# W2's transposes and splits moved into layer 0's FFN blocks 8 to 15, on one Trainium2 core

## The chip, the core and the metric

The kernel runs on one core of one Trainium2 chip. The metric is device microseconds from the start to the end of one execution; lower is better. The core has TensorE (PE, with its weight loads shown apart as PEld), VectorE (DVE), ScalarE (ACT), GpSimd (POOL) and the queue of SyncE (SP), which here only issues DMAs. Each works through its own instructions in order and waits on semaphores that the others raise.

## The reference

x has 32 sequences of 64 positions of 1024 numbers. Two layers run, each adding its result to x. Layer 0 puts x through a long convolution per position (two lengths per sequence) and then through a linear map whose weight is decoded from an 8 bit code by one of two tables, chosen per row. Layer 1 is what the change touches:

```
X  = x after layer 0                       (2048 rows x 1024)
h  = X @ W1.T + b1 + 2 * lora(X)           W1 = L1_cond_W, b1 = L1_cond_b, lora by sequence id
H  = h @ W2.T + b2                         W2 = L1_ffn_W
z  = h @ A                                 A  = L1_ffn_A (32 columns)
out = X + H + delta(z, H)                  a softmax gate over 8 experts
```

Everything is float32.

## The kernel before, in words

Layer 1 is folded: the kernel never forms h. It computes the product of W2 and W1 (called M here, 1024 x 1024, with 40 more columns for A and the gate), and multiplies X by it. For that W2 must lie transposed in memory, and since these products run in the type fp32r, each operand is split into two parts, hi (a copy in fp32r, made by ACT) and lo (value minus hi, made by DVE), and each product is three matmuls: hi with hi, hi with lo, lo with hi (`triple`). The constant b1 turns into W2 times b1, one number per output column; the kernel calls this the bias product (`biasc`).

The stretch that matters has three parts, in PE's order.

**Layer 0's FFN blocks** (line 964 on). The rows are sorted so that each block of 128 needs one weight; there are NB = 17 blocks, numbered 0 to 16. Block j is two halves of 512 output columns, each of eight float32 matmuls (k = 0 to 7) into PSUM bank 2(j % 2) + half. After k = 3 of the second half PE transposes the rows of block j + 1 (`y_columns`, eight transposes of 128 x 128 into banks 4 and 5), and ACT copies them out (line 727). DVE adds the residual to each half (line 1338); POOL gathers the residual rows (line 592), adds the bias (line 600) and scatters the sums to memory (line 608). SP loads the rows of a block two blocks ahead (line 389), beside it one 512 KB tile of W2 in each of blocks 1 to 8 (line 395) and pieces of lora_A (line 398). After block 8 PE makes one small product for the gate's bias (line 982). In each of the last eight blocks, and after them for the last, DVE multiplies one W2 tile by b1 into a scratch tile (line 1349) and sums it (line 1351).

**The transposes of W2** (line 989 on). After block 16, PE transposes W2's eight tiles, two groups of four transposes for each, into banks 4 to 7; ACT writes the hi part (line 752) and DVE the lo part (line 1367). The first tiles of W1 are loaded by SP once W2's first tiles are transposed and all bias products are made (lines 409 and 410), since they land over W2's rows; ACT and DVE split them (lines 747 and 1360). The extra 40 columns are split at lines 733 and 1371.

**The products M** (line 1008 on). There are NW = 12 tiles i, eight of W1 and four of lora_B, each of three column chunks (356, 356 and 352 columns) of 24 matmuls, in banks 3(i % 2) + c. Every tile waits for `lo_done`, and tile 0 also for the last additions of layer 0 (`l0_done`) and for all of W2's parts (`w2t_done`). ACT and DVE take each finished chunk out. SP loads the W1 tile i + 3 when tile i's split has been made; ahead of W1's tile 3 stand on SP's queue the loads of lora_A (line 426), the first three row tiles of layer 1, which wait for the last scatter (line 432), and the store of the bias products (line 462).

Of the kernel before, what the change touches and what calls it, by code (L numbers as in the profile page):

```python
# [25 lines left out]
F32 = mybir.dt.float32  # L26
# [5 lines left out]
ALU = mybir.AluOpType  # L32
# [61 lines left out]
def build_kernel(nc, a, out):  # L94
# [12 lines left out]
    with ctx:  # L107
# [106 lines left out]
        gb_t = act_f[R1_:2 * R1_, KC * T:KC * T + NT * GC].rearrange("p (t g) -> p t g", g=GC)  # L214
        b1_row, junk2 = act_f[:, 0:L], act_f[:, L:2 * L]
        w2_raw = [w2[:, L * n:L * n + L] for n in range(KC)]
# [83 lines left out]
        def _(sp):  # L300
# [84 lines left out]
            for j in range(NB):  # L385
                if j >= 2:
                    sp.wait_ge(yt_full, 2 * j - 2)
                    sp.wait_ge(tok_kept, j - 1)
                sp.dma_start(y_in[j % 2], slots[j]).then_inc(y_rows_in[j % 2], 16)
                if j == 1:  # L390
                    sp.wait_ge(types_done, 1)
                    sp.wait_ge(mux[3], 12 * NQ + 1)
                    sp.dma_start(b1_row, a["L1_cond_b"].partition_broadcast(P)).then_inc(b1_in, 16)
                if 1 <= j <= KC:
                    sp.dma_start(w2_raw[j - 1], a["L1_ffn_W"][P * (j - 1):P * j, :]).then_inc(w2_in, 16)
                for n in range(max(0, 2 * j - 2), 2 * j):
                    who = one_id(n)
                    sp.dma_start(la_store[n // 4, :, :, R0 * (n % 4):R0 * (n % 4) + R0],
                                 lora_a[bass.ds(who, 1)].rearrange("n p k r -> (n p) k r")).then_inc(la_put, 16)
# [6 lines left out]
            def weight_tile(i):  # L406

                if i < 3:
                    sp.wait_ge(w2_full, 2 * i + 2)
                    sp.wait_ge(bias_done, KC)  # L410
                else:
                    sp.wait_ge(lo_done, i - 2)
# [82 lines left out]
        def _(pl):  # L495
# [107 lines left out]
            for j in range(NB + 1):  # L603
# [6 lines left out]
                if j < NB:  # L610
                    add_bias(j)
            pl.wait_ge(w2_full, 2 * KC)
            for i in range(2):
# [5 lines left out]
        def _(ac):  # L619
# [98 lines left out]


            ac.wait_ge(mux[3], 12 * NQ + 1)  # L720
            ac.wait_ge(unit_done, 12 * NQ + 6)
            for j in range(NB):
                for b in range(2):
                    ac.wait_ge(yt_full, 2 * j + b + 1)
                    if j >= 2:
                        ac.wait_ge(l0_full, 2 * j - 2)
                    ac.activation(y_t[j % 2][:, 4 * b:4 * b + 4], ps[:, 4 + b].rearrange("p (k t) -> p k t", k=4),  # L727
                                  ACT.Copy).then_inc(yt_done, 1)


            ac.wait_ge(bias_done, KC)
            ac.wait_ge(aw_done, 2)
            ac.activation(w2t_hi[:, :, L:MW], aw[:, :, :], ACT.Copy).then_inc(g_hi, 1)

            def weight_hi(i):

                ac.wait_ge(raw_in[i % 3], sum(16 if n < KC else 128 for n in range(i % 3, i + 1, 3)))
                if i == 0:
                    ac.wait_ge(yt_full, 2 * NB)
                if i == 1:  # L740
                    ac.wait_ge(l0_done, 2 * NB)
                if i == 2:
                    for n in range(2):
                        ac.wait_ge(x1_scat[n], 16 * ((NB + 1 - n) // 2))
                if i >= 3:
                    ac.wait_ge(m_full, products_done(i - 3))
                ac.activation(x_hi[i % 3], raw[i % 3], ACT.Copy).then_inc(hi_done, 1)

            for n in range(KC):
                for b in range(2):  # L750
                    ac.wait_ge(w2_full, 2 * n + b + 1)
                    ac.activation(w2t_hi[:, 4 * b:4 * b + 4, P * n:P * n + P],
                                  ps[:, 4 + 2 * (n % 2) + b].rearrange("p (k o) -> p k o", k=4), ACT.Copy
                                  ).then_inc(w2_hi, 1)
                if n == 5:
                    weight_hi(0)
            weight_hi(1)
            weight_hi(2)
            ac.wait_ge(zw_made, 2)
            for i in range(KC):  # L760
                for c, (lo, hi) in enumerate(M_CHUNKS):
                    bank = 3 * (i % 2) + c
                    ac.wait_ge(m_full, 3 * i + c + 1)
# [6 lines left out]
            for i in range(KC, NW):  # L770
                for c, (lo, hi) in enumerate(M_CHUNKS):
                    bank = 3 * (i % 2) + c
                    ac.wait_ge(m_full, 3 * i + c + 1)
# [59 lines left out]
        def _(pe):  # L833
# [117 lines left out]
            def y_columns(j):  # L951

                pe.wait_ge(y_rows_in[j % 2], 16 * (j // 2) + 16)
                for b in range(2):
# [5 lines left out]
                    mm.then_inc(yt_full, 1)  # L960

            y_columns(0)
            pe.wait_ge(types_done, 1)
            for j in range(NB):
                kind = pe.value_load(block_type[0:1, j:j + 1], min_val=0, max_val=1)
                pe.wait_ge(yt_done, 2 * j + 2)
                for half in range(2):
# [3 lines left out]
                    for k in range(KC):  # L971
# [3 lines left out]
                        if half and k == 3 and j + 1 < NB:  # L975
                            y_columns(j + 1)
                    mm.then_inc(l0_full, 1)
                if j == KC:
                    pe.wait_ge(bias_in, 48)
# [4 lines left out]
                    mm.then_inc(zb_full, 1)  # L984

            pe.wait_ge(yt_done, 2 * NB)
            pe.wait_ge(zb_done, 1)
            pe.wait_ge(w2_in, 16 * KC)
            for n in range(KC):
                for b in range(2):  # L990
                    if n >= 2:
                        pe.wait_ge(w2t_done, 2 * n + b - 3)
                    for k in range(4):
                        mm = pe.transpose(ps[:, 4 + 2 * (n % 2) + b, P * k:P * k + P],
                                          w2_raw[n][:, P * (4 * b + k):P * (4 * b + k) + P], ident)
                    mm.then_inc(w2_full, 1)


# [6 lines left out]

            pe.wait_ge(l0_done, 2 * NB)
            pe.wait_ge(w2t_done, 2 * KC + 1)
            for i in range(NW):
                pe.wait_ge(lo_done, i + 1)
                for c, (lo, hi) in enumerate(M_CHUNKS):  # L1010
# [4 lines left out]
                    for k in range(KC):  # L1015
                        mm = triple(ps[:, 3 * (i % 2) + c, 0:hi - lo], (x_hi[i % 3], x_lo[i % 3]), k, (w2t_hi, w2t_lo),
                                    lo, hi, k == 0, k == KC - 1)
# [108 lines left out]
        def _(ve):  # L1126
# [192 lines left out]
            with ve.Fori(1, NQ - 1) as q:  # L1319
# [10 lines left out]
            ve.tensor_scalar(block_type[0:1, :], sc[0:1, S_BLK:S_BLK + NB], n_high[0:1, :], None, ALU.is_lt  # L1330
                             ).then_inc(types_done, 1)
            for j in range(NB):
                ve.wait_ge(biased, j + 1)
                if j >= 2:
                    ve.wait_ge(x1_scat[j % 2], 16 * (j // 2))
                for half in range(2):
                    ve.wait_ge(l0_full, 2 * j + half + 1)
                    ve.tensor_tensor(x1_new[j % 2][:, TC * half:TC * half + TC], ps[:, 2 * (j % 2) + half, :],  # L1338
                                     x_res[j % 2][:, TC * half:TC * half + TC], ALU.add).then_inc(l0_done, 1)
                if j >= NB - KC:  # L1340
                    n = j - (NB - KC)
                    if n == 0:
                        ve.wait_ge(w2_in, 16 * KC)
                        ve.wait_ge(b1_in, 16)
                        ve.wait_ge(zb_full, 1)
                        ve.tensor_tensor(zbias, ps[0:GC, 6, 0:1], zbias, ALU.add).then_inc(zb_done, 1)
                    if n:
                        ve.wait_ge(bias_done, n)
                    ve.tensor_tensor(junk2, w2_raw[n], b1_row, ALU.mult).then_inc(junk_made, 1)
                    ve.wait_ge(junk_made, n + 1)  # L1350
                    ve.tensor_reduce(biasc[:, n:n + 1], junk2, AX.X, ALU.add).then_inc(bias_done, 1)
            ve.wait_ge(bias_done, KC)
# [3 lines left out]

            def weight_lo(i):

                ve.wait_ge(hi_done, i + 1)
                ve.tensor_tensor(x_lo[i % 3], raw[i % 3], x_hi[i % 3].bitcast(F32), ALU.subtract).then_inc(lo_done, 1)  # L1360

            ve.wait_ge(g_hi, 1)
            for n in range(KC):
                for b in range(2):
                    ve.wait_ge(w2_hi, 2 * n + b + 1)
                    at = (slice(None), slice(4 * b, 4 * b + 4), slice(P * n, P * n + P))
                    ve.tensor_tensor(w2t_lo[at], ps[:, 4 + 2 * (n % 2) + b].rearrange("p (k o) -> p k o", k=4),
                                     w2t_hi[at].bitcast(F32), ALU.subtract).then_inc(w2t_done, 1)
                if n == 5:
                    weight_lo(0)  # L1370
            ve.tensor_tensor(w2t_lo[:, :, L:MW], aw[:, :, :], w2t_hi[:, :, L:MW].bitcast(F32), ALU.subtract).then_inc(w2t_done, 1)  # L1371
            weight_lo(1)
            weight_lo(2)
            for i in range(KC):
                for c, (lo, hi) in enumerate(M_CHUNKS):
                    hi = min(hi, L)
                    ve.wait_ge(m_hi, 3 * i + c + 1)
                    ve.tensor_tensor(mt_lo[:, i, lo:hi], ps[:, 3 * (i % 2) + c, 0:hi - lo], mt_hi[:, i, lo:hi].bitcast(F32),
                                     ALU.subtract).then_inc(m_free, 1)
# [97 lines left out]
```

## Time and profile before

| | us |
|---|---|
| median of three runs | 1238.8 (1236.7 to 1240.56) |
| the profiled execution | 1238.22 |
| its span, first to last instruction | 1236.2 |
| PE busy | 1049.1 (85%) |
| DVE busy | 564.6 (46%) |
| POOL busy | 305.4 (25%) |
| ACT busy | 254.9 (21%) |
| mean granted TensorE clock | 0.967 of full |

The page gives for each engine the time in which it was executing, the span in forty slices, and the chain of work that ended last: followed back from the last instruction, at each step, to what released it. A change moves the time when it moves a member of this chain. The granted clock is that of TensorE alone, as a share of 2.4 GHz, so 0.5 is its lower level of 1.2 GHz.

### The profile page before, as it was taken

How to read it: one execution, taken by the hardware profiler on the slowest of the kernel's cores; microseconds unless marked ns; L12 is line 12 of the kernel's file. 1: busy time of each engine (PE TensorE's matmuls, PEld its weight loads, DVE VectorE, ACT ScalarE, POOL GpSimd, SP SyncE). 2: the span in 40 equal slices, each digit the busy share in tenths (PEclk: the TensorE clock that was granted, in tenths of full speed). 3: DMA queues.
4: the chain of work that ended last, by engine and by line, in shares of the span. 5: the costliest groups of instructions: out<-in, count | busy, mean ns of one | idle time of the engine just before them, and what ended most of it. 6: DMA issues, size and time to landing. Idle time of an engine off the chain costs nothing.

```text
span 1236.2 us, 22516 instructions
## 1 busy us (share of the span) xinstructions
PE 1049.1 (85%) x7798; PEld 742.7 (60%) x7798; DVE 564.6 (46%) x1259; ACT 254.9 (21%) x684; POOL 305.4 (25%) x261
## 2 busy tenths in 40 slices
PE   0004898888988988959999999889999789999998
PEld 0003566665666665634444444489999668677776
DVE  5984788888888888820000122342210012311211
ACT  3294122222221222210010000132121430101000
POOL 6732434433343433422222333210000000000000
PEclk9997999999999999979999999989999898999999
DMA  5123555655555555365454443282401540332221
GB/s 121 55 89 98 139 161 175 177 168 156 167 173 171 170 156 161 102 185 159 146 148 126 113 114 93 73 173 42 47 20 66 186 158 1 100 115 92 98 94 51
DMA packets 181046, 149.53 MB, mean 121 GB/s; under 512 B 117021, under 2 KB 145181, under 8 KB 180872
## 3 DMA queue, kind: packets, MB, share of 16 engines
q1 hardware_dynamic: 167672, 121.57, 35.3%
q0 software_dynamic: 7472, 26.88, 6.4%
q10 hardware_dynamic: 5856, 0.44, 0.3%
q8 instruction: 32, 0.52, 0.2%
q14 instruction: 14, 0.11, 0.0%
HBM read 117.27 MB, written 33.68 MB: 122 GB/s over the span
## 4 chain that ended last, share of the span: by engine, by line
PE 77%; DVE 9%; ACT 5%; issue 5%; DMA 2%; ACTq 1%; DVEq 0%; SPq 0%; POOL 0%; POOLq 0%
PE ps L1002 26%; PE ps L972 19%; PE ps L878 13%; PE ps L894 10%; DVE ps L1274 2%; PE ps L1039 2%; PE ps L1095 2%; PE ps L958 1%; ACT w L662 1%; ACT w L669 1%; DVE act L1290 1%; DVE w L1164 1%; DVE w L1166 1%; PE ps L1027 1%; PE ps L887 1%
## 5 line engine op out<-in xcount | busy, mean ns | idle before, releaser
L878 PE MATMUL ps<-ruv,act 128*128 128x136 bf16 x3072 | 217.1, 229 | 43.0 <-ACT w L685 42.7
L878 PEld LDWEIGHTS ps<-ruv,act 128*128 128x128 bf16 x3072 | 194.2, 101 | 94.0 <-ACT w L685 57.4
L1274 DVE COPY_PREDICATED ps<-w,ps 128x384 f32<-128x384 uint8 (+7 forms) x768 | 210.0, 325 | 71.7 <-PE ps L878 63.6
L972 PE MATMUL ps<-w,act 128*128 x544 | 238.3, 596 | 0.9 <-ACT act L727 0.8
L1002 PE MATMUL ps<-mt,xs 128*128 128x512 f32 x768 | 184.3, 399 | 0.0
L972 PEld LDWEIGHTS ps<-w,act 128*128 128x128 f32 x544 | 102.6, 191 | 123.9 <-issue 123.9
L1002 PEld LDWEIGHTS ps<-mt,xs 128*128 128x128 f32 x768 | 144.7, 189 | 36.5 <-issue 7.4
L561 POOL TENSOR_TENSOR ruv<-w,cst 128x408 bf16<-128x408 bf16 x128 | 117.7, 941 | 152.5 <-PE ps L878 112.7
L894 PE MATMUL ps<-ruv,w 128*32 128x512 f32 (+3 forms) x1536 | 142.1, 496 | 11.8 <-DMA ruv<-k_pad 11.8
L1002 PE MATMUL ps<-w2t,xs 128*128 128x356 f32 (+1 forms) x864 | 141.5, 326 | 3.3 <-DVE w2t L1371 3.3
L1002 PEld LDWEIGHTS ps<-w2t,xs 128*128 128x128 f32 x864 | 141.3, 189 | 3.5 <-issue 3.5
L685 ACT ACTIVATE w<-ps 128x48 f32 (+3 forms) x384 | 59.9, 207 | 319.0 <-DVE ps L1274 319.0
L1338 DVE TENSOR_TENSOR ruv<-ps,ruv 128x512 f32<-128x512 f32 x34 | 23.5, 692 | 221.6 <-PE ps L972 221.6
L1308 DVE TENSOR_SCALAR act<-act,cst 128x2048 bf16<-128x2048 uint8 x62 | 107.6, 1735 | 0.0
L894 PEld LDWEIGHTS ps<-ruv,w 128*32 128x32 f32 x1536 | 42.0, 109 | 71.3 <-issue 57.1
L854 PE MATMUL ps<-identb,w 128*128 128x128 bf16 x64 | 7.7, 267 | 71.5 <-ACT w L669 71.5
L1394 DVE TENSOR_TENSOR xs<-act,xs 128x1024 fp32r<-128x1024 f32 x16 | 19.6, 1224 | 102.0 <-ACT xs L807 101.8
L727 ACT ACTIVATE act<-ps 128x512 f32<-128x512 f32 x34 | 18.6, 594 | 229.5 <-PE ps L958 229.5
L608 POOL DMA_INDIRECT x_rows<-ruv,tok x17 | 22.7, 1338 | 163.6 <-DVE ruv L1338 163.6
L854 PEld LDWEIGHTS ps<-identb,w 128*128 128x128 bf16 x64 | 5.8, 121 | 73.3 <-issue 60.6
L545 POOL DMA_INDIRECT sorted_rows<-act,slot x16 | 16.1, 1004 | 126.5 <-DVE slot L1245 126.5
L1388 DVE TENSOR_TENSOR w<-ps,act 32x128 f32<-32x128 f32 x16 | 4.6, 290 | 87.0 <-PE ps L1039 86.7
(200 smaller groups left out, 832.3 us busy)
## 6 DMA issues: line engine op xcount, KB each, us to landing
ruv<-k_pad SPq DMA_DIRECT2D x128, 256.0 KB, 3.7
act<-code_lo SPq DMA_DIRECT2D x128, 128.0 KB
act<-x_rows SPq DMA_DIRECT2D x32, 512.0 KB, 4.2
ruv<-sorted_rows SPq DMA_DIRECT2D x17, 520.0 KB, 3.6
w<-in_x SPq DMA_DIRECT2D x64, 128.0 KB, 4.2
out_rows<-act SPq DMA_DIRECT2D x16, 512.0 KB, 2.9
w<-in_L_ffn_W SPq DMA_DIRECT2D x8, 512.0 KB, 4.8
w<-in_L_cond_W SPq DMA_DIRECT2D x8, 512.0 KB, 4.8
```

The costliest lines, as they stand in the source:

```text
L561: ins = pl.tensor_tensor(lb[pr % 2][:, g], lp[:, 2 * pr + g, 0:3 * A17].rearrange("p (s a) -> p s a", s=3).unsqueeze(2) .broadcast_to([P, ...
L608: pl.indirect_dma_start(x1_rows, bass.IndirectOffsetOnAxis(ap=tok[:, j - 1, 0:1], axis=0), x1_new[(j - 1) % 2], None).then_inc(x1_scat[(j ...
L685: ins = ac.activation(w[:, first:end, bass.ds(q * 64 + 16 * pr, 16)].rearrange("p k (g o) -> p g k o", g=2), src[:, :, :, :, row], ACT.Copy)
L878: mm = pe.matmul(ps[:, 2 + 2 * j + g, at:at + A17 * 8], oh[pr % 2][:, g, k * P:k * P + P], lb[pr % 2][:, g, part].rearrange("p o a -> p (o ...
L894: mm = pe.matmul(ps[32 * hh:32 * hh + 32, bank, lo - 512 * bank:512], ut[:, j, 32 * hh:32 * hh + 32], toe[:, hh, lo - P * j:512 * bank + 5 ...
L972: mm = pe.matmul(ps[:, bank, :], y_t[j % 2][:, k], w01[:, bass.ds(kind * (KC * L) + (L * k + TC * half), TC)], start=(k == 0), stop=(k == ...
L1002: mm = pe.matmul(out, wp[:, k, :], xp[:, k, lo:hi], start=(first and part == 0), stop=(last and part == 2))
L1039: mm = pe.matmul(ps[:, 2 + 3 * (v % 2), 0:2 * P], zw[v % 2][:, k, :], x1t[:, k, 2 * P * v:2 * P * v + 2 * P], start=(k == 0), stop=(k == K ...
L1095: pe.matmul(ps[:, 2 * (t % 3) + half, :], stat[:, P * t:P * t + P], side[t % 3][:, TC * half:TC * half + TC], start=False, stop=True).then ...
L1274: ve.copy_predicated(rows[:, :, :, 0:w], m.unsqueeze(3).broadcast_to([P, 2, 8 * (end - first), w]), rows[:, :, :, w:2 * w]).then_inc(mux[s ...
L1308: ve.tensor_scalar(oh[nxt % 2], rep[nxt // 2][:, nxt % 2].rearrange("p (g i) -> p g i", g=2), cc(C_LOW), None, ALU.is_equal).then_inc(oh_d ...
L1338: ve.tensor_tensor(x1_new[j % 2][:, TC * half:TC * half + TC], ps[:, 2 * (j % 2) + half, :], x_res[j % 2][:, TC * half:TC * half + TC], AL ...
```

## The change

The eight W2 tiles are transposed inside blocks 8 to 15 of layer 0's FFN: tile n in block 8 + n, after k = 3 of the first half, always into banks 6 and 7. ACT's hi parts and DVE's lo parts move with them, and the split of the 40 extra columns moves to block 1, as does the small gate product with DVE's use of it. The W2 tiles are loaded two at a time in blocks 1 to 4. The bias product of tile n is made in block 8 + n in place, over the rows of W2 that were just transposed, in two pieces (992 and 32 columns) since b1 now lies in two places. The W1 tiles 0 to 2 may be loaded as soon as the bias product of the W2 tile beneath them is made, and tile 0 of W1 is split by ACT and DVE at the end of block 15's work, before block 16's additions. M's tiles start in banks 3 to 5 in place of 0 to 2, so tile 0 waits only for block 15's additions; tile 1 waits for block 16's. POOL's clearing of the tiles `zw` waits for the bias products and no longer for the transposes.

```diff
 SP, block loop:
-                    sp.dma_start(b1_row, a["L1_cond_b"].partition_broadcast(P)).then_inc(b1_in, 16)
-                if 1 <= j <= KC:
-                    sp.dma_start(w2_raw[j - 1], a["L1_ffn_W"][P * (j - 1):P * j, :]).then_inc(w2_in, 16)
+                    for part, b1_row in b1_at:
+                        sp.dma_start(b1_row, a["L1_cond_b"][part].partition_broadcast(P)).then_inc(b1_in, 16)
+                if 1 <= j <= KC // 2:
+                    for n in range(2 * j - 2, 2 * j):
+                        sp.dma_start(w2_raw[n], a["L1_ffn_W"][P * n:P * n + P, :]).then_inc(w2_in, 16)
 SP, weight_tile(i), i < 3:
-                    sp.wait_ge(w2_full, 2 * i + 2)
-                    sp.wait_ge(bias_done, KC)
+                    sp.wait_ge(bias_done, i + 1)
 POOL, after the blocks:
-            pl.wait_ge(w2_full, 2 * KC)
+            pl.wait_ge(bias_done, KC)
 ACT, in the loop over blocks j, after the copies of y_columns:
+                if j == 1:
+                    ac.wait_ge(aw_done, 2)
+                    ac.activation(w2t_hi[:, :, L:MW], aw[:, :, :], ACT.Copy).then_inc(g_hi, 1)
+                if KC <= j < 2 * KC:
+                    w2_columns_hi(j - KC)
+                if j == NB - 1:
+                    weight_hi(0)
 PE:
+            def w2_columns(n):
+
+                if n == 0:
+                    pe.wait_ge(zb_done, 1)
+                    pe.wait_ge(w2_in, 16 * KC)
+                for b in range(2):
+                    if n:
+                        pe.wait_ge(w2t_done, 2 * n + b)
+                    for k in range(4):
+                        mm = pe.transpose(ps[:, 6 + b, P * k:P * k + P],
+                                          w2_raw[n][:, P * (4 * b + k):P * (4 * b + k) + P], ident)
+                    mm.then_inc(w2_full, 1)
...
                         if half and k == 3 and j + 1 < NB:
                             y_columns(j + 1)
+                        if half == 0 and k == 3 and KC <= j < 2 * KC:
+                            w2_columns(j - KC)
                     mm.then_inc(l0_full, 1)
-                if j == KC:
+                if j == 1:
...
-            pe.wait_ge(yt_done, 2 * NB)
-            pe.wait_ge(zb_done, 1)
-            pe.wait_ge(w2_in, 16 * KC)
-            for n in range(KC):
-                for b in range(2):
...
-            pe.wait_ge(l0_done, 2 * NB)
+            pe.wait_ge(l0_done, 2 * NB - 2)
+            pe.wait_ge(yt_done, 2 * NB)
             pe.wait_ge(w2t_done, 2 * KC + 1)
             for i in range(NW):
+                if i == 1:
+                    pe.wait_ge(l0_done, 2 * NB)
                 pe.wait_ge(lo_done, i + 1)
...
-                        mm = triple(ps[:, 3 * (i % 2) + c, 0:hi - lo], ...
+                        mm = triple(ps[:, 3 * (1 - i % 2) + c, 0:hi - lo], ...
 DVE, in the loop over blocks j, before the additions:
+                if j == 1:
+                    ve.wait_ge(zb_full, 1)
+                    ve.tensor_tensor(zbias, ps[0:GC, 6, 0:1], zbias, ALU.add).then_inc(zb_done, 1)
+                    ve.wait_ge(g_hi, 1)
+                    ve.tensor_tensor(w2t_lo[:, :, L:MW], aw[:, :, :], w2t_hi[:, :, L:MW].bitcast(F32), ALU.subtract
+                                     ).then_inc(w2t_done, 1)
+                if KC <= j < 2 * KC:
+                    w2_columns_lo(j - KC)
+                if j == NB - 1:
+                    weight_lo(0)
 and after the additions:
-                if j >= NB - KC:
...
-                    ve.tensor_tensor(junk2, w2_raw[n], b1_row, ALU.mult).then_inc(junk_made, 1)
+                if KC <= j < 2 * KC:
+                    n = j - KC
+                    ve.wait_ge(b1_in, 32)
+                    ve.wait_ge(w2_full, 2 * n + 2)
+                    for part, b1_row in b1_at:
+                        ve.tensor_tensor(w2_raw[n][:, part], w2_raw[n][:, part], b1_row, ALU.mult
+                                         ).then_inc(junk_made, 1)
+                    ve.wait_ge(junk_made, 2 * n + 2)
+                    ve.tensor_reduce(biasc[:, n:n + 1], w2_raw[n], AX.X, ALU.add).then_inc(bias_done, 1)
```

`w2_columns_hi(n)` and `w2_columns_lo(n)` hold the two ACT copies and the two DVE subtractions of one W2 tile that lines 752 and 1367 hold before.

## Rows read from the trace of the kernel before

**Rows 1.** The page: span, busy time of PE, and slices with the clock.

```profile
span 1236.2 us, 22516 instructions
PE 1049.1 (85%) x7798; PEld 742.7 (60%) x7798; DVE 564.6 (46%) x1259; ACT 254.9 (21%) x684; POOL 305.4 (25%) x261
...
PEclk9997999999999999979999999989999898999999
```

**Rows 2.** Chain that ended last, in order of time: start us, us, what.

```profile
765.68 13.73 PE ps L972 x32
779.41 0.87 PE ps L958 x8
780.29 17.18 PE ps L972 x40
...
802.41 4.20 PE ps L994 x20
...
813.29 0.41 DVE w2t L1371
...
813.79 86.29 PE ps L1002 x523
```

**Rows 3.** Windows: us, busy time by engine, granted clock, DMA share, GB/s.

```profile
560.00:603.00 43.00, 43.00 (x115) 19.89 (x114) 4.15 (x6) 2.94 (x6) 13.35 (x12) 1.00 0.54 157
...
720.00:783.00 63.00, 63.00 (x178) 30.12 (x177) 14.94 (x16) 5.43 (x10) 20.75 (x16) 1.00 0.34 99
```

**Rows 4.** Windows around the start of the products M, same columns.

```profile
797.47:813.79 16.32, 9.68 (x65) 8.26 (x63) 14.90 (x23) 11.65 (x20) 4.87 (x4) 0.88 0.44 129
813.79:827.03 13.24, 13.24 (x74) 13.24 (x75) 3.23 (x4) 0.94 (x2) 0.55 (x1) 0.89 1.12 202
827.03:838.70 11.67, 11.67 (x74) 11.67 (x73) 2.68 (x4) 2.62 (x7) 0.00 (x0) 1.00 0.56 132
```

**Rows 5.** Windows of 1 us each, same columns.

```profile
804.00:805.00 1.00, 1.00 (x7) 1.00 (x6) 0.95 (x3) 0.60 (x1) 0.00 (x0) 0.50 1.15 348
...
815.00:816.00 1.00, 1.00 (x5) 1.00 (x4) 0.96 (x1) 0.00 (x0) 0.00 (x0) 0.50 1.26 291
```

**Rows 6.** Groups by line, 797.4 to 813.8 us: busy us, mean ns, idle before.

```profile
L1367 DVE TENSOR_TENSOR w2t<-ps,w2t 128x512 fp32r<-128x512 f32 x16 | 10.1, 686 | 1.3 <-ACT w2t L752 1.2
...
L752 ACT ACTIVATE w2t<-ps 128x512 fp32r<-128x512 f32 x16 | 8.6, 608 | 1.2 <-PE ps L994 1.1
...
L747 ACT ACTIVATE xs<-w 128x1024 fp32r<-128x1024 f32 x3 | 3.1, 1104 | 0.0
L1360 DVE TENSOR_TENSOR xs<-w,xs 128x1024 fp32r<-128x1024 f32 x2 | 2.4, 1224 | 0.0
L614 POOL MEMSET w<- 128x1024 f32 x2 | 1.9, 948 | 10.4 <-PE ps L994 10.3
```

**Rows 7.** Groups by line, 547 to 797 us, same columns.

```profile
L1338 DVE TENSOR_TENSOR ruv<-ps,ruv 128x512 f32<-128x512 f32 x33 | 22.8, 692 | 215.5 <-PE ps L972 215.5
...
L1351 DVE TENSOR_REDUCE biasc<-act 128x1 f32<-128x1024 f32 x7 | 8.5, 1220 | 0.2
L1349 DVE TENSOR_TENSOR act<-w,act 128x1024 f32<-128x1024 f32 x7 | 8.5, 1214 | 0.0
...
L982 PE MATMUL ps<-bias,aw 128*40 128x1 f32 x16 | 0.8, 178 | 0.0
```

**Rows 8.** Timeline of SP's queue, around the start of M.

```profile
812.51 1.32 SPq L426 DMA_DIRECT2D w<-la_store  x2
814.02 1.47 SPq L432 DMA_DIRECT2D act<-x_rows  x3
...
816.00 16.33 SPq L414 DMA_DIRECT2D w<-in_L_cond_W  x4
```

**Rows 9.** Timeline of POOL: the scatter of block 16.

```profile
798.47 1.72 POOL L608 DMA_INDIRECT x_rows<-ruv,tok  x1 [9.63 <-DVE ruv L1338]
```

**Rows 10.** Timeline of ACT: the split of W1's tile 3.

```profile
829.62 1.06 ACT L747 ACTIVATE xs<-w 128x1024 fp32r<-128x1024 f32 x1 [1.97 <-DMA w<-in_L_cond_W]
```

More of the change, by code:

```diff
@@ L214, in build_kernel @@
         gb_t = act_f[R1_:2 * R1_, KC * T:KC * T + NT * GC].rearrange("p (t g) -> p t g", g=GC)
-        b1_row, junk2 = act_f[:, 0:L], act_f[:, L:2 * L]
+        b1_at = ((slice(0, 992), ruv[:, 2 * ROW + 4 * L:2 * ROW + 4 * L + 992]), (slice(992, L), act_f[:, 20384:20416]))
         w2_raw = [w2[:, L * n:L * n + L] for n in range(KC)]
@@ L717, in _, with weight_hi, w2_columns_hi @@
             quad(NQ - 1, True)
+            def weight_hi(i):
+                ac.wait_ge(raw_in[i % 3], sum(16 if n < KC else 128 for n in range(i % 3, i + 1, 3)))
+                if i == 0:
+                    ac.wait_ge(yt_full, 2 * NB)
+                    ac.wait_ge(tok_kept, NB)
+                if i == 1:
+                    ac.wait_ge(l0_done, 2 * NB)
+                if i == 2:
+                    for n in range(2):
+                        ac.wait_ge(x1_scat[n], 16 * ((NB + 1 - n) // 2))
+                if i >= 3:
+                    ac.wait_ge(m_full, products_done(i - 3))
+                ac.activation(x_hi[i % 3], raw[i % 3], ACT.Copy).then_inc(hi_done, 1)
+            def w2_columns_hi(n):
+                for b in range(2):
+                    ac.wait_ge(w2_full, 2 * n + b + 1)
+                    ac.activation(w2t_hi[:, 4 * b:4 * b + 4, P * n:P * n + P],
+                                  ps[:, 6 + b].rearrange("p (k o) -> p k o", k=4), ACT.Copy).then_inc(w2_hi, 1)
             ac.wait_ge(mux[3], 12 * NQ + 1)
@@ L728, in _ @@
                                   ACT.Copy).then_inc(yt_done, 1)
[L731 to L747, printed above, removed]
-            for n in range(KC):
-                for b in range(2):
[L751 to L755, printed above, removed]
+                if j == 1:
[4 more added lines that the diff above has]
+                if j == NB - 1:
                     weight_hi(0)
@@ L761, in _ @@
                 for c, (lo, hi) in enumerate(M_CHUNKS):
-                    bank = 3 * (i % 2) + c
+                    bank = 3 * (1 - i % 2) + c
                     ac.wait_ge(m_full, 3 * i + c + 1)
@@ L771, in _ @@
                 for c, (lo, hi) in enumerate(M_CHUNKS):
-                    bank = 3 * (i % 2) + c
+                    bank = 3 * (1 - i % 2) + c
                     ac.wait_ge(m_full, 3 * i + c + 1)
@@ L960, in y_columns @@
                     mm.then_inc(yt_full, 1)
+            def w2_columns(n):
+                if n == 0:
+                    pe.wait_ge(zb_done, 1)
+                    pe.wait_ge(w2_in, 16 * KC)
+                for b in range(2):
+                    if n:
[4 more added lines that the diff above has]
+                    mm.then_inc(w2_full, 1)
             y_columns(0)
@@ L984, in _ @@
                     mm.then_inc(zb_full, 1)
-            pe.wait_ge(yt_done, 2 * NB)
-            pe.wait_ge(zb_done, 1)
-            pe.wait_ge(w2_in, 16 * KC)
[L989 to L996, printed above, removed]
             def triple(out, w, k, x, lo, hi, first, last):
@@ L1004, in triple @@
                 return mm
-            pe.wait_ge(l0_done, 2 * NB)
+            pe.wait_ge(l0_done, 2 * NB - 2)
+            pe.wait_ge(yt_done, 2 * NB)
             pe.wait_ge(w2t_done, 2 * KC + 1)
             for i in range(NW):
+                if i == 1:
+                    pe.wait_ge(l0_done, 2 * NB)
                 pe.wait_ge(lo_done, i + 1)
@@ L1015, in _ @@
                     for k in range(KC):
-                        mm = triple(ps[:, 3 * (i % 2) + c, 0:hi - lo], (x_hi[i % 3], x_lo[i % 3]), k, (w2t_hi, w2t_lo),
+                        mm = triple(ps[:, 3 * (1 - i % 2) + c, 0:hi - lo], (x_hi[i % 3], x_lo[i % 3]), k, (w2t_hi, w2t_lo),
                                     lo, hi, k == 0, k == KC - 1)
@@ L1331, in _, with weight_lo, w2_columns_lo @@
                              ).then_inc(types_done, 1)
-            for j in range(NB):
+            def weight_lo(i):
+                ve.wait_ge(hi_done, i + 1)
+                ve.tensor_tensor(x_lo[i % 3], raw[i % 3], x_hi[i % 3].bitcast(F32), ALU.subtract).then_inc(lo_done, 1)
+            def w2_columns_lo(n):
+                for b in range(2):
+                    ve.wait_ge(w2_hi, 2 * n + b + 1)
+                    at = (slice(None), slice(4 * b, 4 * b + 4), slice(P * n, P * n + P))
+                    ve.tensor_tensor(w2t_lo[at], ps[:, 6 + b].rearrange("p (k o) -> p k o", k=4),
+                                     w2t_hi[at].bitcast(F32), ALU.subtract).then_inc(w2t_done, 1)
+            for j in range(NB):
+                if j == 1:
[8 more added lines that the diff above has]
+                    weight_lo(0)
                 ve.wait_ge(biased, j + 1)
@@ L1339, in _ @@
                                      x_res[j % 2][:, TC * half:TC * half + TC], ALU.add).then_inc(l0_done, 1)
-                if j >= NB - KC:
[L1341 to L1348, printed above, removed]
-                    ve.tensor_tensor(junk2, w2_raw[n], b1_row, ALU.mult).then_inc(junk_made, 1)
-                    ve.wait_ge(junk_made, n + 1)
-                    ve.tensor_reduce(biasc[:, n:n + 1], junk2, AX.X, ALU.add).then_inc(bias_done, 1)
+                if KC <= j < 2 * KC:
[7 more added lines that the diff above has]
+                    ve.tensor_reduce(biasc[:, n:n + 1], w2_raw[n], AX.X, ALU.add).then_inc(bias_done, 1)
             ve.wait_ge(bias_done, KC)
@@ L1354, in _ @@
             ve.tensor_tensor(biasc[:, :], biasc[:, :], bias[:, 2 * KC:3 * KC], ALU.add).then_inc(bias_done, 1)
[L1357 to L1371, printed above, removed]
             weight_lo(1)
@@ L1377, in _ @@
                     ve.wait_ge(m_hi, 3 * i + c + 1)
-                    ve.tensor_tensor(mt_lo[:, i, lo:hi], ps[:, 3 * (i % 2) + c, 0:hi - lo], mt_hi[:, i, lo:hi].bitcast(F32),
+                    ve.tensor_tensor(mt_lo[:, i, lo:hi], ps[:, 3 * (1 - i % 2) + c, 0:hi - lo], mt_hi[:, i, lo:hi].bitcast(F32),
                                      ALU.subtract).then_inc(m_free, 1)
```

## The prediction

> **What bounds the kernel now.** I read the page first. PE is busy for 1049.1 of 1236.2 us, and no other engine comes near [rows 1]. So the question is where PE stands still. The digits of the granted clock are all 9 through the long run of float32 matmuls, with an 8 in the slice from about 803 to 834 us [rows 1]; that is where the change works.
>
> Next, the chain in order of time. In layer 0's FFN it is PE alone: 13.73 us of matmuls (line 972) and 0.87 us for the eight transposes of the next block's rows (line 958), 14.61 us a block. The last run, 17.18 us from 780.29, ends block 16 at 797.47 [rows 2]. The products M (line 1002) begin at 813.79 [rows 2]. Between them the chain goes through DVE, ACT and the W2 transposes in turn, and ends with DVE's split of the extra columns (line 1371). In those 16.32 us PE is busy for 9.68, at a mean clock of 0.88 [rows 4]. So this stretch is bound by a hand-over from engine to engine, not by PE's work.
>
> The windows behind it show a second cost. M's tile 0 takes 13.24 us, tile 1 takes 11.67 us, and the only difference is the clock: 0.89 against 1.00 [rows 4]. In the single microsecond at 815 us it is 0.50, the lower level of 1.2 GHz [rows 5]. PE had just stood idle for most of the 3.8 us before 813.8. Tile 0 thus pays 13.24 - 11.67 = 1.57 us for the pause ahead of it.
>
> During the blocks the other engines have room: from 560 to 603 us DVE is busy for 4.15 of 43 us, ACT for 2.94, POOL for 13.35, and the DMA share is 0.54, while PE is busy for 43.00 at clock 1.00; from 720 to 783 us, with the bias products, DVE is busy for 14.94 of 63 [rows 3].
>
> **The change part by part.**
>
> *The gap between block 16 and M goes: -16.32 us* [rows 4]. What ended it were W2's parts, the tile 0 split and the additions. In the changed code W2's last tile is transposed in block 15 and split there; tile 0 needs only block 15's additions. Is anything late next? Tile 0's own split: its rows land over W2's tile 0, whose bias product is made in block 8; SP issues the load once block 16's row load has gone, in block 13 or 14. ACT makes the hi part (1.10 us [rows 6]) after the copies of block 16's rows, in the last quarter of block 15. DVE makes the lo part (1.22 us [rows 6]) after block 15's last addition, product and sum, so it ends about 0.69 + 1.3 + 1.22 + 1.22 = 4.4 us [rows 6, 7] into block 16, which lasts 13.7 us [rows 2]: some 9 us early. I leave 0.1 us for the hand-over.
>
> *The transposes become PE work inside the blocks: +6.96 us.* Sixty-four transposes in groups of eight, just like line 958's, which cost 0.87 us a group in the same setting, between matmuls of another bank [rows 2]. 8 x 0.87 = 6.96. Bounds: at best what the array needs beyond a block's 13.73 us, the same 0.87; at worst a switch of its own on either side. The same-sized group of line 958 already contains its switches, so I take 0.87 and leave +-0.5 us in total. Would PE wait? Group b of tile n waits for DVE's lo part of the same bank a whole block (over 14 us) before. The copies for one tile take 2 x 0.61 us on ACT and 2 x 0.69 us on DVE [rows 6]; no wait. The W2 tiles are all asked for by block 4, used from block 8.
>
> *The clock at M's start: -1.57 us* [rows 4]. With PE busy up to the first matmul of M, nothing that preceded the low clock is left. Bounds: 0 (it falls anyway) to -1.57; I take -1.57, since in the long stretches without a pause the clock is 1.00 [rows 3].
>
> *Moved at no cost.* The small gate product (0.8 us of PE, line 982 [rows 7]) is paid after block 1 instead of block 8. DVE now waits for it before block 1's additions; queued behind are those additions, the scatter and, at PE, block 3's banks, needed one block later; if that cover went it would cost about the 7 us by which the first addition is late. The 40 extra columns are split there too. The bias product keeps its two DVE steps (1.21 and 1.22 us [rows 7]) plus a piece of 32 columns, for which I allow 0.1 to 0.2 us. DVE's load per block becomes 2 x 0.69 (additions) + 2 x 0.69 (lo parts) + 1.21 + 0.15 + 1.22 = 5.3 us out of 15.5. The lo parts stand ahead of the first half's addition, but their transposes end 4.3 us into the block (a quarter of 13.73, and 0.87) and the half itself is full only after 7.7, so they are gone before; PE needs the freed bank a block later. ACT's becomes 1.1 + 1.2 = 2.3 us. SP issues one more W2 tile (512 KB) in blocks 1 to 4 and none in 5 to 8; row loads are issued almost two blocks before use, and the DMA share is 0.54 [rows 3], so even a load taking twice as long is hidden. Cover gone: one late row load would cost some us, once.
>
> *What is late after M's start.* Tile 1 needs block 16's additions, then hi and lo: 0.69 + 1.10 + 1.22 = 3.0 us [rows 6, 7] against tile 0's 11.67 [rows 4]: 8.6 us to spare. Tile 2 also waits for the last scatter, which starts about 1 us after block 16 and takes 1.72 us to issue [rows 9]; with an allowance of 7 us to land and 2.3 us of splitting that is 12 us against 23.3. Tile 3 is the tightest: its load stands behind POOL's clearing of zw (2 x 0.95 us [rows 6]), the lora_A loads and the x1 loads. Before, SP reached it at 816.00 [rows 8] and its data was there at 829.62 [rows 10], 13.6 us later. Now block 16 ends at 797.47 + 6.96 = 804.4; POOL scatters to 807 or 808, clears until 810; SP gets to W1's tile 3 by about 814, and it is there by 828, split by 830. PE wants it at 804.5 + 3 x 11.67 = 839.5. 9 us to spare. From there on loads, splits and stores hang on `lo_done` and `wb_free`, that is on PE's own progress, so the whole rest moves with M.
>
> *Sum:* -16.32 + 6.96 + 0.1 - 1.57 = -10.83 us. Against the profiled execution's 1238.22 us (2 us more than its span) that gives 1227.4. The median of the runs, 1238.8, lies 0.6 above the profiled one; I keep 1227.4, and the range takes in the difference.
>
> **The rivals.**
>
> *A, forecast: 1227.4*, own range 1225.5 to 1229.5. For it: the chain is all PE on both sides of the gap. Chance 0.78.
>
> *B, the clock falls at M's start anyway* or PE waits for something short there. Then the 1.57 us are not regained: 1229.0. For it: the gate fell twice here [rows 5]. Against: both times after a pause that is gone. 0.10.
>
> *C, W1's tile 3 is late.* The hand-over of the loads after block 16 is compressed: if the load takes twice its 13.6 us because it shares the queue with the x1 loads, it lands at 841.5, the split ends at 844, PE stands for 4.3 us and again gets a slow start of 1.6: 1233.3. For it: the DMA share is 1.12 around there [rows 4]. Against: the order and sizes on the queue are the same as before, and the first three W1 tiles are out of the way by then. 0.05.
>
> *D, slower: the transposes pull PE's clock down inside the blocks.* At 804 us PE is busy for the whole microsecond with W2's transposes, and the clock is 0.50 [rows 5]. If twice as many transposes per block make it fall once in each of blocks 8 to 15, at the price that tile 0 shows (1.57 us), that is 8 x 1.57 = 12.6 us: 1240.0. It turns the sign from seven falls on. Against: a group of transposes stands in every block already and the clock there is 1.00 [rows 3]; and the low clock at 804 follows a pause. 0.03. The Trainium skill (TensorE: Matmul & The Clock Gate, part 4 on PE-mode transposes) states that a transpose does not count as busy for the clock in the way that a matmul does. By that rule the time would be this rival's 1240.0 rather than 1227.4, if the blocks' matmuls did not make up for the transposes; the trace so far bears out that they do, with one group in each block at a clock of 1.00 from 560 to 603 us and from 720 to 783 [rows 3].
>
> *E, it doesn't do what it says:* one of the in-order waits ties PE to DVE or ACT (the gate product's wait at block 1, the W2 groups' waits, the split of tile 0 behind DVE's bias product), so that most of the gap only moves into the blocks: about 0 to -4 us, 1234 to 1238. For it: DVE's queue is longer than before. Against: the margins above are all over 3 us. 0.04.
>
> **How the numbers follow.** About 0.3% (3.7 us) is what a measurement of this kernel can tell from no change. A, B and C, and the better half of E, lie beyond it on the fast side: 0.94. The rest of E is within: 0.03. D: 0.03. The range for 8 in 10 takes A with the median's 0.6 us and the runs' own spread of about 2 us to either side, and B: 1225.0 to 1231.0; C, D and E are left out.
>
> **What would show it.** In the changed profile: L958-like groups of the W2 transposes at 0.87 us in blocks 8 to 15 and block length 15.5 us there (14.6 elsewhere); block 16 ending near 804.4; M's first matmul within 0.2 us of it; tile 0 at 11.7 us with clock 1.00; the same matmuls of M from then on, all 10.8 us earlier; ACT's idle ahead of W1's tile 3 ended by PE, not by a DMA, or a landing before 830. Wrong would be: a clock below 1.00 in blocks 8 to 15 (D), PE idle before a W2 group or at the gate product (E), PE idle before M's tile 3 (C), a tile 0 of 13 us (B).

## The result and the profile after

| | us |
|---|---|
| before, five runs | 1236.7 median (1234.98 to 1240.56) |
| after, five runs | 1224.57 median (1223.81 to 1228.13) |
| ratio | 0.9893, 95% interval 0.9876 to 0.9911 |
| profiled execution after | 1226.39, span 1224.6 |

The change makes the kernel 1.1% faster, by 11.0 to 15.3 us by the interval. The forecast was 1227.4 with a range from 1225.0, and 10.8 us faster: the right sign and a size just short of the interval's near end, but the median lies 0.43 us below the range.

The chain that ended last, in order of time, of the changed kernel [rows 2 answers to it]. Line 988 is the FFN's matmul, 961 `y_columns`, 974 the W2 transposes, 1007 `triple`, 1035 the transposes of X, 1047 the z products:

```profile
779.77 0.87 PE ps L974 x8
780.64 6.87 PE ps L988 x16
787.51 0.87 PE ps L961 x8
788.38 17.17 PE ps L988 x40
805.55 139.98 PE ps L1007 x864
```

(The lines show the end of block 15 and all of block 16.) Each of blocks 8 to 15 now holds two groups of 0.87 us between runs of 6.87 us. Block 16 ends and M begins at the same 805.55: no row lies between. Windows of the same kernel:

```profile
664.00:788.00 124.00, 124.00 (x387) 61.99 (x386) 38.33 (x53) 17.38 (x33) 40.65 (x32) 1.00 0.41 118
788.38:805.55 17.17, 17.17 (x42) 7.60 (x41) 6.80 (x6) 1.63 (x3) 4.06 (x2) 1.00 0.08 31
805.55:817.21 11.66, 11.66 (x75) 11.66 (x74) 4.18 (x6) 2.94 (x4) 4.73 (x4) 1.00 0.66 205
```

PE is busy without a break through blocks 8 to 15 at a clock of 1.00, and M's tile 0 takes 11.66 us where it took 13.24 [rows 4]. The queues behind M's start, SP first, then ACT with W1's tile 3 [rows 8, 10]:

```profile
814.62 17.51 SPq L415 DMA_DIRECT2D w<-in_L_cond_W  x5
```

```profile
825.99 1.06 ACT L734 ACTIVATE xs<-w 128x1024 fp32r<-128x1024 f32 x1 [8.12 <-DMA w<-in_L_cond_W]
```

Still a DMA ends ACT's idle time, but its data is split long before PE wants it, at 805.55 + 3 x 11.67 = 840.6.

To see where the time went I cut each profile at the same five points of the chain (first FFN matmul, end of block 16, start and end of M, end). "Gap" is what lies between block 16 and M, and "behind M" is everything from M's last matmul to the last instruction:

| us | before | before_again | before_third | after | after_again | after_third | after_fourth | after_fifth |
|---|---|---|---|---|---|---|---|---|
| FFN | 250.5 | 251.4 | 251.2 | 258.7 | 258.3 | 258.7 | 258.8 | 258.7 |
| gap | 16.32 | 16.43 | 16.47 | 0.00 | 0.00 | 0.00 | 0.00 | 0.00 |
| M | 141.5 | 141.8 | 141.8 | 140.0 | 140.0 | 140.0 | 140.0 | 140.0 |
| behind M | 280.9 | 280.6 | 279.5 | 279.1 | 277.4 | 279.0 | 279.2 | 279.0 |

The means differ by +7.6 (FFN), -16.4 (gap), -1.7 (M) and -1.6 us (behind M), -12.1 us together. What lies ahead of the first FFN matmul does not differ: 548.3 us in the mean before, 548.6 after, with single profiles from 546.9 to 551.4. The first three differences are the terms of the sum. The fourth was forecast as nothing.

### The profile page after: what moved, and what is told of

Read it like the earlier page. It is cut to its first block, busy times and chain, and to the rows that moved or that the text cites. A ratio compares the mean times of both kernels' runs of the same rounds, so it can differ in the third digit from the quotient of the medians.

```text
span 1224.6 us, 22529 instructions
## 1 busy us (share of the span) xinstructions
PE 1041.3 (85%) x7798; PEld 735.8 (60%) x7798; DVE 564.8 (46%) x1267; ACT 254.8 (21%) x684; POOL 305.8 (25%) x261
## 4 chain that ended last, share of the span: by engine, by line
PE 76%; DVE 9%; issue 6%; ACT 5%; DMA 2%; ACTq 1%; DVEq 1%; SPq 0%; POOL 0%; POOLq 0%
PE ps L1007 26%; PE ps L988 19%; PE ps L881 12%; PE ps L897 9%; DVE ps L1282 3%; PE ps L1047 2%; PE ps L1103 2%; PE ps L961 1%; ACT w L663 1%; ACT w L670 1%; DVE act L1298 1%; DVE w L1172 1%; PE ps L1035 1%; DVE w L1174 1%; ACT w L686 1%
## 5 line engine op out<-in xcount | busy, mean ns | idle before, releaser
L881 PEld LDWEIGHTS ps<-ruv,act 128*128 128x128 bf16 x3072 | 191.7, 101 | 95.8 <-ACT w L686 57.9
L988 PE MATMUL ps<-w,act 128*128 x544 | 240.8, 598 | 0.9 <-ACT act L750 0.8
```

The source lines that it names most:

```text
L881: mm = pe.matmul(ps[:, 2 + 2 * j + g, at:at + A17 * 8], oh[pr % 2][:, g, k * P:k * P + P], lb[pr % 2][:, g, part].rearrange("p o a -> p (o ...
L988: mm = pe.matmul(ps[:, bank, :], y_t[j % 2][:, k], w01[:, bass.ds(kind * (KC * L) + (L * k + TC * half), TC)], start=(k == 0), stop=(k == ...
```

## The experiments

The changed kernel was compared with the kernel before five times in all: the result above, and on four further occasions, each on another chip, beside other experiments.

**The two kernels again.**

> The kernel before once more, for a second profile. The changed kernel's profile is 11.6 us shorter in span; 1.8 us of that lies behind the products M, in the sixteen small gate matmuls of lines 1071 and 1074, which ran at the lower clock in the profile of before. Theory N (where the clock falls there is chance): a second profile of the same kernel can show these matmuls at about 3.4 us in place of 5.2, and the time is within 2 us of 1237. Theory S (the change shortens them): they take 5.2 us again, and the span stays at 1236.

> The changed kernel once more. Theory N: the ratio to before is about (1236.7 - 10.8) / 1236.7 = 0.9913, give or take 0.002, and the sixteen gate matmuls may take 5.2 us here. Theory S: 12.5 us or more below before again, ratio 0.990 or less, and the gate matmuls at 3.4 us. Both: block 16 to M within 0.1 us, M's tile 0 at 11.7 us.

> The changed kernel a third time, beside the others on one chip. Theory N (the 1.3 us by which the first comparison went below my sum is spread of the low clock from run to run): ratio 0.991, within 0.002, and a stage behind M of 277 to 281 us. Theory S (the change shortens the stage behind M): ratio 0.990 or less and a stage behind M of 279 us or less, as in the two profiles so far (279.1, 277.4), against 280.9 and 280.6 in the two of before.

> The changed kernel a fourth time, for the pooled difference and one more profile of the stage behind M. Low clock by chance: a stage of 277.4 to 280.7 us, set by how long the clock is low in it; the ratio 0.991. The change itself takes about 1 us more out of it: ratio near 0.990 again.

> A third profile of the kernel before. If the low clock behind M is chance: 277.4, 279.0 or 280.7 us, at one third each. If the kernel before always has the most of it: 280.6 us or more again.

> The changed kernel as control of the other two. My sum 10.8 us under before (0.9913); with the bank effect about 12.5 (0.990).

Measured: before_again 1.0004 of before (0.9987 to 1.0021); before_third is a single run of 1239.16 us, taken for its profile. The changed kernel, in order of the comparisons, 0.9893, 0.9908, 0.9904, 0.9909 and 0.9906; medians 1224.57, 1227.69, 1226.56, 1229.38 and 1226.12 us. The differences of the means are -12.0, -11.4, -11.7, -10.6 and -12.0 us: -11.5 on average, with an interval of 0.7 to either side (from the spread of the five). So the change is worth 11.5 us, and the sum of 10.8 lies at the near edge of that interval. The first comparison's 1224.57 was the lowest of five medians; the other four lie within the forecast range. The expectations turn on the small matmuls of the softmax gate (lines 1071 and 1074 before, 1079 and 1082 after), which PE makes 61 to 65 us behind M's end. The second profile of before showed them at 6.05 us in all, and the third at 5.28, not at 3.4; the changed kernel's five showed 3.4, 4.0, 3.4, 3.4 and 3.4. On that count the reading as mere chance did not hold. But one variant that keeps all of the change, pause3 below, shows 5.2 us again.

**Every W2 transpose twice.**

```diff
-                    for k in range(4):
+                    for k in (0, 1, 2, 3, 0, 1, 2, 3):
                         mm = pe.transpose(ps[:, 6 + b, P * k:P * k + P],
```

> Every transpose of W2 is made twice, in place; all else as in the changed kernel. My sum: eight more groups of 0.87 us, 7.0 us over the changed kernel, clock still 1.00 in blocks 8 to 15. Rival (transposes pull the clock down, or the second set is hidden in gaps of the matmul stream): some blocks at a lower clock and 10 us or more over it, or clearly less than 7.

Measured: 1234.43 us (1229.93 to 1238.92) against 1227.69 for the changed kernel beside it, 6.7 us more by the medians (5.6 by the ratios, 0.9953 and 0.9908). Chain and window of this kernel:

```profile
707.09 1.75 PE ps L974 x16
```

```profile
667.50:798.37 130.87, 130.87 (x449) 68.86 (x449) 39.05 (x53) 18.25 (x33) 40.67 (x32) 1.00 0.38 112
```

The second set costs its full 0.87 us a block (1.75 for sixteen transposes, where line 961's eight take 0.87), 8 x 0.87 = 7.0 in all, and even with three times eight transposes in a block the clock stays at 1.00. That rules out rival D, the falling clock: in this mix of work the transposes cost what they last, no more and no less. The Trainium skill (TensorE: Matmul & The Clock Gate, Part 4: PE-mode transpose) says that a transpose does not count as PE-busy in the same way. The trace shows no fall from it here, at a clock of 1.00 from 667.50 to 798.37 us; whether the transposes count or the matmuls around them make up for it, this run does not tell apart.

**Pauses put back before M.**

```diff
             pe.wait_ge(w2t_done, 2 * KC + 1)
+            pe.wait_ge(lo_done, 2)          # pause3; pause9 waits for 3
             for i in range(NW):
```

> PE waits before M's tile 0 also for tile 1's split (two more parts in fp32r), about 3.1 us after block 16. If a pause of this length costs only itself: 3.1 us over the changed kernel. If the clock falls after it as it did after the 3.3 us pause of the kernel before: 4.7 us over it, tile 0 at 13.2 us.

> TensorE waits before M's tile 0 for tile 2's split too, which waits for the last scatter: a pause of about 9 us. If the clock term is paid once for a pause however long: 9 us and 1.5 to 2.8 us for the low clock (the profiles with a pause of 3.3 to 3.4 us showed M 1.55, 1.80 and 2.78 us longer than 139.98), together 10.5 to 12 us over the changed kernel, as slow as the kernel before. If it grows with the pause: M at 144 us or more.

The chain of pause3 at M's start, and its window behind it:

```profile
803.63 0.70 DVE ruv L1370
...
804.42 1.06 ACT xs L734
...
805.51 1.24 DVE xs L1344
...
806.99 23.02 PE ps L1007 x125
```

```profile
806.99:820.00 13.01, 13.01 (x65) 13.01 (x66) 2.28 (x3) 1.99 (x3) 2.39 (x2) 0.79 0.95 209
```

One microsecond behind the pause of pause9:

```profile
816.00:817.00 1.00, 1.00 (x4) 1.00 (x5) 0.00 (x0) 0.00 (x0) 0.00 (x0) 0.50 1.15 275
```

Measured: pause3 has a pause of 3.38 us and M at 142.8 us, 2.8 over 139.98. Its median is 1231.74, 4.1 us over the changed kernel beside it, where the profile's two parts make 3.4 + 2.8 = 6.2; its seven runs lie 8 us apart, so the times bear the pause out and not its exact price. Pause9 came out at 6.98 us, since the scatter landed sooner than I had allowed, and M took 142.5 us, 2.5 over; its median is 1235.63, 9.1 over the changed kernel beside it (7.0 + 2.5 = 9.5). So a pause costs itself and the low clock after it: 2.8 and 2.5 us here, 1.6 to 1.8 in the three profiles of before. In these two profiles, one for each length, the second part did not grow with the pause. The term for the clock at M's start is thereby shown from the other side: PE's pause brings it (in pause3 the clock falls while PE stands still, to a mean of 0.86 from 805 to 806 us), and its removal takes it away.

**The banks.** In the changed kernel, M's tiles begin in banks 0 to 2 again (the first pair of lines, and the same swap in the three other places that name these banks), and tile 0 waits for block 16's additions:

```diff
-                    bank = 3 * (1 - i % 2) + c
+                    bank = 3 * (i % 2) + c
...
-            pe.wait_ge(l0_done, 2 * NB - 2)
+            pe.wait_ge(l0_done, 2 * NB)
```

> Undoes one part: M's tiles begin in banks 0 to 2 as before, so tile 0 waits for block 16's additions too. Theory: TensorE pauses 0.75 us (one addition of 0.69 us and the hand-over), too short for the clock to fall, so 0.7 to 0.8 us over the changed kernel, not measurable in the time but in the trace; the stage behind M stays as it is. Theory S in the form that the banks of the last tiles shorten that stage: it grows back to 280.6 us or more. Rival for the clock: it falls even after 0.75 us and M takes 141.5 us instead of 139.98.

> A second profile of the changed kernel with M's first tile in banks 0 to 2. The first one showed 280.7 us behind M, as the two of before did, and no kernel with tile 0 in banks 3 to 5 showed more than 279.1. If the banks do it: 280.6 us or more again. If it is where the low clock happens to fall: any of 277.4, 279.0 and 280.7 us.

> The changed kernel with M's tiles beginning in banks 0 to 2. If the banks matter: 0.8 us for the wait and 2 us more than the changed kernel beside it. If not: 0.8 us more, not to be told from none.

The wait shows as it was worked out, for banks_back_third, with the clock behind it:

```profile
807.39 0.70 DVE ruv L1369
...
808.14 21.97 PE ps L1007 x134
```

```profile
809.00:810.00 1.00, 1.00 (x8) 1.00 (x7) 0.73 (x1) 0.23 (x1) 1.00 (x2) 1.00 0.09 37
```

In all three profiles the pause is 0.77 or 0.78 us and M takes 140.25 us, 0.27 more than without it, at no low clock; where the 0.27 comes from was not looked into. The stage behind M was 280.7, 280.5 and 280.6 us, and the gate matmuls took 6.0 to 6.2. In time: 1226.63 against 1226.56 us in one comparison, 1229.72 (one run) against 1229.38, and 1230.57 against 1226.12 in the last (ratios 0.9933 and 0.9906). Since profiles and times pointed different ways, I changed the banks alone in the kernel before, so that M's tiles begin in banks 3 to 5 there: the first pair of lines above the other way round, in the same four places (two of ACT, one of PE, one of DVE).

> The kernel before with one part of the change alone: M's tiles begin in banks 3 to 5. Everything else is as before, the 16.3 us gap too. If the banks take something out of the stage behind M: 2 us under the kernel before, stage of 277.4 to 279.2 us. If it is chance where the low clock falls: within 1 us of the kernel before, and a stage that may as well be 279.5 to 280.9 us.

Measured: 1240.31 us, 1.0009 of before (0.9991 to 1.0027). No time was gained: the interval leaves out the 2 us that a gain by the banks would have been. But its profile does have a stage behind M of 279.1 us and the gate matmuls at 3.40, as the changed kernel has; what it lost is in M, 143.0 us against 141.5 to 141.8 in the profiles of before. Behind M's start, 816.59, its clock was low for longer:

```profile
821.00:822.00 1.00, 1.00 (x5) 1.00 (x4) 0.00 (x0) 0.00 (x0) 0.00 (x0) 0.50 0.93 336
```

This is about 5 us into M, where the clock of before was at 1.00 again from 817.00 on, 3.2 us into M. So in that one profile 1.3 us moved from one stage to the other, and the banks are no gain in the kernel before. In the changed kernel no pause stands ahead of M, so there a shorter stage behind M could count in full. Sorted by the bank that M starts in, the profiles do not overlap: behind M the nine that start in bank 3 (five of the changed kernel, double, both pauses, before_flip) took 277.3 to 279.2 us, the six that start in bank 0 (three of before, three of banks_back) 279.5 to 280.9. That points at the banks, but how they would move the clock was not shown.

**Where the 1.6 us behind M lie.** The gate matmuls as windows, before and after:

```profile
1020.23:1025.46 5.23, 5.23 (x33) 5.21 (x33) 0.00 (x0) 1.25 (x1) 0.00 (x0) 0.61 0.01 3
```

```profile
1010.16:1013.55 3.39, 3.39 (x33) 3.37 (x33) 0.00 (x0) 1.25 (x1) 0.00 (x0) 0.98 0.02 5
```

The same 33 records take 5.23 us at a mean clock of 0.61 and 3.39 us at 0.98. In these rows nothing but the clock differs. PE stands still again and again in this stage while ACT copies, and the clock falls somewhere in it in every profile; what changes is where, and for how long PE works under it. Behind M the changed kernel's total varies between 277.4 and 279.2 us, and three kernels that only shift M's start (double, pause9, pause3) show 277.4, 277.3 and 279.0. What decides the place was not found.

**A version that beats both.** The stage behind M has waits that the changed kernel leaves. First the z product of rows 0 and 1 goes ahead of the fourth tile's transposes:

```diff
             for v in range(8):
-                if v < 7:
+                if v == 0:
+                    x1_columns(2)
+                    z_unit(0)
+                    x1_columns(3)
+                elif v < 7:
                     x1_columns(2 * v + 2)
                     x1_columns(2 * v + 3)
-                z_unit(v)
+                if v:
+                    z_unit(v)
```

> The changed kernel with one more edit, in the stage behind M: TensorE makes the first z product (line 1047 in the changed kernel, eight float32 matmuls, 3.5 to 4.2 us) before it transposes the fourth row tile, for whose load it stands still 4.0 us in the changed kernel's profile. My theory of that stage (the product hides in the wait for the load): 3 to 4 us under the changed kernel. Rival (the stage is set by ScalarE's copies, which come in the same order as before): within 1 us of it.

Measured: 1224.56 us, 0.989 of before (0.9869 to 0.9911), 2.0 us under the changed kernel beside it (1226.56, 0.9904). The sign is that of my theory, but the two intervals overlap widely, so the times do not tell 2 us from nothing. The chain does show the part that the edit aimed at: the wait of 4.0 us for the fourth row tile's load, which stands in it in all five profiles of the changed kernel, is gone. Then ACT's order in the same stage:

```diff
-                if v >= 2:
-                    z_rows(v - 2)
                 if 2 <= v < 5:
                     tile_hi(v - 2)
+                if v >= 2:
+                    z_rows(v - 2)
```

> The early z product once more, and in the same stage ScalarE makes its three parts of the output's first tiles (1.06 us each) before it waits for the z rows, not after them. My theory: in the chain of the stage these three stand between a z product and the next copies, and ScalarE is idle in the wait they move into, so 3 x 1.06 = 3.2 us off; with the early product's 2 to 3 us, 5 to 6 us under the changed kernel. Rival: TensorE's own products fill the stage, and it is less than 1 us better than with the early product alone.

Measured, both edits together: 1219.41 us, ratio 0.984 (0.9826 to 0.9853), against 1229.38 and 0.9909 for the changed kernel beside it: 8.5 us better by the ratios, 10.0 by the medians, more than the 5 to 6 expected. ACT in the changed kernel, and then in z_best:

```profile
964.52 0.47 ACT L797 ACTIVATE w<-ps,small 32x256 f32<-32x256 f32 x1 [3.36 <-PE ps L1055]
...
965.39 1.06 ACT L810 ACTIVATE xs<-act 128x1024 fp32r<-128x1024 f32 x1
966.47 1.09 ACT L790 ACTIVATE act<-ps 128x512 f32<-128x512 f32 x2
```

```profile
966.27 1.06 ACT L810 ACTIVATE xs<-act 128x1024 fp32r<-128x1024 f32 x1
969.61 0.47 ACT L797 ACTIVATE w<-ps,small 32x256 f32<-32x256 f32 x1 [2.28 <-PE ps L1055]
...
970.49 1.08 ACT L790 ACTIVATE act<-ps 128x512 f32<-128x512 f32 x2
```

The split (line 810) has left the way between the z rows and the next copies, and ACT's wait shrank from 3.36 to 2.28 us. From M's end to the gate the stage took 56.6 us against 61.5 to 64.8 in the changed kernel's profiles. In z_best's profile the clock is low only from about 1003 us on, where the gate matmuls begin, and these take 6.2 us. The fair partner is after_again, whose clock is 1.00 all the way to the gate and which took 61.5 us there, so the two edits are worth 4.8 us up to the gate. Behind M as a whole z_best took 274.2 us against 277.4 to 279.2, that is 3.2 to 5.0 less. The timed difference of 8.5 to 10.0 is more than that, and where the rest lies is open: the profiled execution was the slowest of z_best's five (1223.12), and the changed kernel beside it, four runs, had the highest of its five medians.

## Why the prediction was right or wrong

*The gap, -16.32 + 0.1*: right. It is 0.00 us in five profiles. DVE's and ACT's parts of tile 0 were ready in time, as worked out, and not even the 0.1 us allowed for the hand-over shows.

*The transposes, +6.96*: right. 0.87 us each, shown by the chain and again by doubling them.

*The clock at M's start, -1.57*: right, -1.7 in the mean of the profiles. Pauses put back bring 2.5 to 2.8 us of low clock back.

*Moved at no cost*: held. The gate product sits behind block 1 now, the W2 loads (now 5.8 us to land by the page) and the bias products are hidden; PE did not wait for any.

*What is late after M's start*: right within 2 us. SP reached W1's tile 3 at 814.6 (814 forecast), its data was there at 826.0 (828). Rival C did not happen.

*The step that failed* is the last of that part: "From there on loads, splits and stores hang on `lo_done` and `wb_free`, that is on PE's own progress, so the whole rest moves with M." The work did move with M, but the low clock behind M did not stay where it was: that stage is 1.6 us shorter in the mean of the profiles. The page's row of the clock showed it low in places there [rows 1]; I priced the clock at M's start only and left its other falls out of the sum and of the range. On the other side the FFN stage grew by 0.6 us more than the transposes explain, in its first 24 matmuls, which start at the low clock in every profile. No run gives the change a part in that: pause3 and pause9 have the same code up to there, and the same matmuls took them 12.5 and 12.1 us, where the changed kernel's profiles have 13.0 to 13.6 and those of before 12.2 to 13.1. The two together are -1.0 us, which with M's 0.1 and the gap's 0.2 makes up the difference between 12.1 in the profiles and 10.8.

*The level and the range* failed with it. The sum was taken off the profiled execution's 1238.22 us, and the range was set around that and three runs' median of 1238.8; the five runs of the same comparison have 1236.7. So of the 2.8 us between 1227.4 and 1224.57, 1.5 are the level and 1.3 the size of the change (12.1 between the medians, 10.8 forecast). Either alone would have left the median within the range. Five medians of the changed kernel itself lie between 1224.6 and 1229.4, nearly 5 us apart, so a range of 6 us that also had to hold the unknowns of the change was too narrow at its lower end. Whether the stage behind M owes its 1.6 us to the change or to chance is not settled: the profiles keep apart the kernels whose M starts in bank 0 and in bank 3, and before_flip's own profile explains why its time did not follow, but the first banks_back's time (1226.63 against 1226.56) did not follow either, and no cause is shown.

## What to carry to other kernels

Where a chain passes from engine to engine between two long runs of TensorE, count the gap whole, then subtract what its TensorE work costs inside the runs: here 16.3 less 7.0. Add what the pause costs after itself, by comparing the first tile behind it with the second: here 1.6. And before giving a range, look for every other place where the clock falls: each is a term of 1 to 2 us here, and it can be another in the next profile of the same kernel. Take the level from more runs than three, or forecast the difference and not the time.

## What the runs showed of the hardware

A pause of 0.77 us before M left the clock at 1.00 and cost 0.27 us beyond itself. Pauses of 3.4 and 7.0 us were followed by a stretch at 0.50 and cost M 2.8 and 2.5 us. The kernel before stands still for 3.3 us at the end of its 16.3 us gap (PE works for 9.7 us of the rest), and it paid 1.6 to 1.8 us in M, in before_flip 3.1. So pauses of nearly one length (3.3 and 3.4 us) cost from 1.6 to 3.1 us, and the one twice as long no more than that. The changed kernel's medians on four further occasions, each on another chip, ranged over 3.3 us (1226.1 to 1229.4), while its ratio to the kernel before, run beside it, stayed within 0.9904 to 0.9909.
